# A one-core decoder layer: PSUM banks shared out anew, normalisation on ScalarE, fewer scratch writes

## The edit

The one exp pair goes. There are two max pairs, used in turn, and exp scores claim one of the four shared banks for each half of a step, as do the two halves of `rq`. The normalisations of layernorms 1 and 2 move from VectorE to ScalarE (`out = x * rstd + shift`, with the shift prepared on GpSimd), and so does the scaling of the context's attention. The scratch has its terms next to each other, so that one DMA writes a part to all of its terms from a repeated source: five writes of queries and three of keys a batch, issued part by part. The down projection keeps the weights' high and low parts side by side in `dn_both` and multiplies both in one matmul of 512 columns; VectorE then adds the two halves. The loads of the memory matrix go from ScalarE's queue to SyncE's, and TensorE begins with 14 transposes of the identity instead of 10. All orders are new.

```diff
-    EXP_PAIRS, MAX_PAIRS, SHARED_BANKS = 1, 1, 4
+    MAX_PAIRS, SHARED_BANKS = 2, 4
...
-    q_scratch = nc.dram_tensor("q_scratch", [B, G * HP * HH, TERMS, DH, S], bf16, kind="Internal").ap()
+    q_scratch = nc.dram_tensor("q_scratch", [B, G * HP * HH, DH, TERMS, S], bf16, kind="Internal").ap()
...
-        exp_pair = [bank_pair(f"exp_pair{i}") for i in range(EXP_PAIRS)]
         max_pair = [bank_pair(f"max_pair{i}") for i in range(MAX_PAIRS)]
...
+            "exp": lambda n: (sems["probs_ready"], HH * (n[0] * SUB + n[1]) + n[2] + 1),
+            "rq": lambda n: (sems["rq_high"], 1) if n == (0, 1) else (sems["rq_low"], max(2 * n[0] + n[1], 1)),
...
+            elif key[0] == "exp":
+                in_turn += [("exp", (*key[1], hh)) for hh in range(HH)]
+            elif key[0] == "rq":
+                in_turn += [("rq", (key[1], g)) for g in range(G2)]
...
                 if stage == "qw":
...
+                    b, part = n
+                    sp.wait_ge((sems["q_high"], sems["q_mid"], sems["q_low"])[part], b + 1)
+                    to = q_scratch[b].rearrange("(c h) d n t -> c (h d) n t", c=CC)
+                    copies = len(range(TERMS)[Q_TERMS[part]])
+                    if copies == 1:
+                        sp.dma_start(to[:, :, Q_TERMS[part].start].rearrange("c p t -> p c t"), q_parts[:, part])\
+                            .then_inc(q_written[b], 16)
+                    else:
+                        for c in range(CC):
+                            sp.dma_start(to[c, :, Q_TERMS[part]],
+                                         q_parts[:, part, c, :].unsqueeze(1).broadcast_to([P, copies, S]))\
+                                .then_inc(q_written[b], 16)
...
             def inverse_root(i, b):
                 pool.wait_ge(moments_ready[i], b + 1)
                 step(pool.tensor_scalar(rstd[:, i, b], moments[:, i, b, :, 1:2], EPS, 1.0, ALU.add, ALU.mult))
+                if i == 2:
+                    pool.tensor_tensor(rstd[:, i, b], rstd[:, i, b], half[:, :, :], ALU.pow).then_inc(rstd_ready[i], 1)
+                    return
+                pool.tensor_scalar(shift[:, i, b], moments[:, i, b, :, 0:1], -1.0, None, ALU.mult)\
+                    .then_inc(shift_ready[i], 1)
                 pool.tensor_tensor(rstd[:, i, b], rstd[:, i, b], half[:, :, :], ALU.pow).then_inc(rstd_ready[i], 1)
+                pool.wait_ge(shift_ready[i], 2 * b + 1)
+                pool.wait_ge(rstd_ready[i], b + 1)
+                pool.tensor_tensor(shift[:, i, b], shift[:, i, b], rstd[:, i, b], ALU.mult).then_inc(shift_ready[i], 1)
...
+            def normalise(to, src, done, i, b):
+                act.wait_ge(rstd_ready[i], b + 1)
+                act.wait_ge(shift_ready[i], 2 * (b + 1))
+                for t in range(ST):
+                    act.activation(to[:, t], src[:, t], ACT.Identity, scale=rstd[:, i, b, t], bias=shift[:, i, b, t])\
+                        .then_inc(done, 1)
...
+                if stage == "xattn":
+                    act.wait_ge(sems["energy_rec"], n + 1)
+                    for t in range(ST):
+                        act.activation(energy[:, t], energy[:, t], ACT.Copy, scale=energy_stat[:, n, 2, t:t + 1])\
+                            .then_inc(sems["xattn_ready"], 1)
...
-            keep_busy(10)
+            keep_busy(14)
...
                     for hh in range(HH):
-                        if k >= EXP_PAIRS:
-                            pe.wait_ge(sems["probs_ready"], HH * (k - EXP_PAIRS) + hh + 1)
+                        ps, _ = claim("exp", (u, i, hh))
                         rows = slice(HALF * hh, HALF * hh + ROWS + MROWS)
-                        pe.matmul(exp_pair[k % EXP_PAIRS][:, hh * 512:(hh + 1) * 512],
+                        pe.matmul(ps[:, :],
...
-                        for m, (yy, w) in enumerate(((y_hi, dn_hi), (y_hi, dn_lo), (y_lo, dn_hi))):
-                            last = pe.matmul(ps[:, 0:D], yy[:, f, t * P:(t + 1) * P], w[:, f, :],
-                                             start=(f, m) == (0, 0), stop=(f, m) == (FC - 1, 2))
+                        if f > 0:
+                            pe.matmul(ps[:, 0:D], y_lo[:, f, t * P:(t + 1) * P], dn_both[:, f, 0], start=False, stop=False)
+                        last = pe.matmul(ps[:, :], y_hi[:, f, t * P:(t + 1) * P],
+                                         dn_both[:, f].rearrange("p k d -> p (k d)"), start=f == 0, stop=f == FC - 1)
+                        if f == 0:
+                            pe.matmul(ps[:, 0:D], y_lo[:, f, t * P:(t + 1) * P], dn_both[:, f, 0], start=False, stop=False)
...
-                    dve.tensor_tensor(pre3[:, t], ps[:, 0:D], x2b[:, t], ALU.add).then_inc(sems["down_added"], 1)
+                    step(dve.tensor_tensor(pre3[:, t], ps[:, 0:D], x2b[:, t], ALU.add))
+                    dve.tensor_tensor(pre3[:, t], ps[:, D:2 * D], pre3[:, t], ALU.add).then_inc(sems["down_added"], 1)
```

More of the change, by code:

```diff
@@ L38 @@
[L38 to L52, removed]
@@ L53 @@
-<cross:3 cross:3 <down:2.0 down:2.0 <down:2.1 x2T:3 down:2.1 <up:3.0 up:3.0 <up:3.1 up:3.1 <up:3.2 up:3.2 <up:3.3
-up:3.3 <down:3.0 <down:3.1 down:3.0 down:3.1
+BANK_ORDER = """
[3 rows of a table added]
+"""
+BANK_ORDER = """
[5 rows of a table added]
+"""
+BANK_ORDER = """
[5 rows of a table added]
+"""
+PE_ORDER = """
+wkvT:0 xT:0 kv:0 wqT:0 <q:0 q:0 ctxT:0 ctxT:1 xwT:0 xT:1 rk:0 rq:0 xq:0 max:0.0 max:0.1 rq:1 rq:2 max:0.2 mem:0.0
+mem:0.1 <q:1 max:0.3 max:1.0 rq:3 q:1 loraT:0 max:1.1 vt:0 loraT:1 xk:0 max:1.2 xq:1 kv:1 xT:2 energy:0 maxT:0
+max:1.3 mem:1.0 loraT:2 xT:3 max:2.0 vt:1 mem:1.1 energy:1 kv:2 xattnT:0 <q:2 max:2.1 maxT:1 max:2.2 exp:0.0 q:2
@@ L198, in build_decoder @@
         rstd = sb("rstd", [P, 3, B, ST, 1], fp32)
+        shift = sb("shift", [P, 2, B, ST, 1], fp32)
         half = sb("half", [P, ST, 1], fp32)
@@ L317, in build_decoder @@
         rstd_ready = [sem(f"rstd_ready{i + 1}") for i in range(3)]
+        shift_ready = [sem(f"shift_ready{i + 1}") for i in range(2)]
         stored = sem("stored")
@@ L345, in build_decoder @@
             bank_of[key], before_in[key] = int(i), holder.get(i)
-            use_of[key] = (use_of[holder[i]] if i in holder else 0) + (key[0] != "pv")
+            use_of[key] = (use_of[holder[i]] if i in holder else 0) + (key[0] not in ("pv", "exp", "rq"))
             holder[i] = key
@@ L605, in _ @@
                         .then_inc(sems["xT_ready"], 1)
-                if stage == "xT" and n == 0:
+                if stage == "mix":
                     act.wait_ge(sems["ld_weight"], 16)
@@ L854, in _ @@
                             for g in range(G2):
+                                if (c, part) == (0, 0):
+                                    to.append(claim(stage, (n, g))[0])
                                 rows = slice(HALF * g + QUARTER * (hp // 2), HALF * g + QUARTER * (hp // 2 + 1))
-                                last = pe.matmul(exp_pair[0][:, (g * CC + c) * S:(g * CC + c + 1) * S],
+                                last = pe.matmul(to[g][:, c * S:(c + 1) * S],
                                                  sel_q[rows, hp % 2, part], q_parts[rows, part, c, :],
@@ L1177, in _ @@
                     dve.wait_ge(sems["energy_exp"], ST * (n + 1))
-                    step(dve.reciprocal(energy_stat[:, n, 2, :], energy_stat[:, n, 1, :]))
-                    for t in range(ST):
-                        dve.tensor_scalar(energy[:, t], energy[:, t], energy_stat[:, n, 2, t:t + 1], None, ALU.mult)\
-                            .then_inc(sems["xattn_ready"], 1)
+                    dve.reciprocal(energy_stat[:, n, 2, :], energy_stat[:, n, 1, :]).then_inc(sems["energy_rec"], 1)
                 if stage == "up_l":
```

222 lines of the change are left out of this document (112 added, 110 removed), and 22 rows, old and new, of the table BANK_ORDER.

## What the kernel has to compute

```python
def _layernorm(x, axis=-1, eps=1e-05):
    return (x - mean) / sqrt(var + eps)

# 1. attention: 4 query groups x 8 heads of width 8, keys and values shared by the groups
q, k, v = x @ Wq.T, x @ Wk.T, x @ Wv.T            # 256, 64 and 64 wide
probs = softmax(einsum('bsqhd,bthd->bqhst', q, k) / sqrt(8))
a_dot = einsum('bqhst,bthd->bsqhd', probs, v)
a_mem = elu(q) @ memory / (elu(q) @ memory_norm)
x = _layernorm(x + a_dot * (1 - w) + a_mem * w)   # w = sigmoid(memory_weight)
# 2. mixing by a context
att = softmax((ctx @ Wq2.T + bq) @ (ctx @ Wk2.T + bk).T)
x = _layernorm(x + einsum('bln,bmn->blm', x, att))
# 3. feed forward, 1024 wide, weights of 4 bits with scales, plus low-rank terms
h = relu(x @ w_up + b_up + x @ up_a @ up_b)
x = _layernorm(x + h @ w_down + b_down + h @ down_a @ down_b)
```

## The kernel as it stood

| | us |
|---|---|
| median of 3 runs (lowest, highest) | 214.23 (213.57, 214.78) |
| the profiled execution | 214.26 |
| its span, first to last instruction | 212.1 |
| busy: TensorE, VectorE, ScalarE, GpSimd | 193.0, 160.4, 136.2, 89.3 |
| mean granted TensorE clock | 0.981 |

### Profiler output for the unedited kernel

The page is one execution under the profiler, slowest core; times in us unless marked ns, Lnnn a source line. Parts: engine busy times, 40 slices in busy tenths (PEclk is TensorE's granted clock), DMA queues, the critical chain, the costliest instruction groups (busy, mean ns, idle before and its releaser), DMA issues.

```text
span 212.1 us, 4193 instructions
## 1 busy us (share of the span) xinstructions
PE 193.0 (91%) x1432; PEld 118.4 (56%) x1432; DVE 160.4 (76%) x274; ACT 136.2 (64%) x299; POOL 89.3 (42%) x153
## 2 busy tenths in 40 slices
PE   4899997499889999999989997999999999999990
PEld 4675653255235455335326834764456658998990
DVE  6229899979999999999999788577962227735763
ACT  0537757637687888778686986667789873641510
POOL 8003968843560140141300466016318440876813
PEclk9999999759999999999999999999999999999998
DMA  6786723437131109242700000000100000001001
GB/s 186 154 173 187 160 69 99 115 89 128 25 90 40 32 14 180 53 104 57 168 5 2 1 3 0 2 4 2 49 5 3 0 3 2 0 5 49 25 25 49
DMA packets 24392, 12.51 MB, mean 59 GB/s; under 512 B 6644, under 2 KB 24244, under 8 KB 24372
## 3 DMA queue, kind: packets, MB, share of 16 engines
q1 hardware_dynamic: 23748, 12.09, 23.9%
q10 hardware_dynamic: 624, 0.17, 0.3%
HBM read 8.08 MB, written 4.00 MB: 57 GB/s over the span
## 4 chain that ended last, share of the span: by engine, by line
PE 50%; DVE 30%; issue 10%; POOL 3%; ACT 3%; ACTq 2%; POOLq 0%; DVEq 0%
DVE maxes L1212 15%; PE shared L1049 9%; PE shared L1063 8%; PE shared L1004 8%; PE exp_pair L987 5%; PE shared L774 5%; PE max_pair L964 4%; DVE arena_b L1105 3%; PE shared L825 2%; PE shared L888 2%; PE shared L1033 2%; PE shared L869 1%; DVE early L1186 1%; PE exp_pair L856 1%; PE shared L816 1%
## 5 line engine op out<-in xcount | busy, mean ns | idle before, releaser
L1212 DVE TENSOR_REDUCE maxes<-max_pair 128x4 f32<-128x1024 f32 x64 | 77.9, 1217 | 11.7 <-PE max_pair L964 11.5
L720 ACT ACTIVATE probs<-exp_pair 128x512 f32<-128x512 f32 x128 | 69.6, 601 | 22.9 <-PE exp_pair L987 22.2
L1004 PE MATMUL shared<-probs,V 128*32 128x512 f32 x256 | 32.8, 602 | 0.0
L964 PE MATMUL max_pair<-KT,QT 48*128 48x256 bf16 x256 | 25.6, 277 | 7.3 <-DVE maxes L1212 7.1
L987 PE MATMUL exp_pair<-QT,KT 50*128 50x512 bf16 x128 | 28.5, 389 | 0.6 <-ACT probs L720 0.3
L537 POOL CAST max_parts<-maxes 128x16 bf16<-128x16 f32 x16 | 3.6, 226 | 45.8 <-DVE maxes L1212 45.6
L964 PEld LDWEIGHTS max_pair<-KT,QT 48*128 48x128 bf16 x256 | 9.0, 95 | 23.1 <-DVE maxes L1212 16.5
L987 PEld LDWEIGHTS exp_pair<-QT,KT 50*128 50x128 bf16 x128 | 7.4, 93 | 24.1 <-ACT probs L720 15.8
L577 POOL TENSOR_TENSOR y_lo<-arena_b,y_hi 128x512 fp32r<-128x512 f32 x12 | 15.7, 1314 | 11.6 <-ACT y_hi L759 11.6
L1049 PE MATMUL shared<-x_hi,up_hi 128*128 128x256 f32 x64 | 19.3, 301 | 0.1
L1063 PE MATMUL shared<-dn_hi,y_hi 128*128 128x256 f32 x64 | 19.1, 299 | 0.0
(11 more groups left out here) (150 smaller groups left out, 378.8 us busy)
## 6 DMA issues: line engine op xcount, KB each, us to landing
q_scratch<-arena_b SPq DMA_DIRECT2D x36, 64.0 KB, 2.1
QT<-q_scratch SPq DMA_DIRECT2D x24, 96.0 KB, 3.1
xs<-in_x SPq DMA_DIRECT2D x4, 256.0 KB, 3.2
early<-in_L_ffn_w_down_q SPq DMA_DIRECT2D x4, 256.0 KB, 5.9
early<-in_L_ffn_w_up_q SPq DMA_DIRECT2D x4, 256.0 KB, 6.4
out<-arena_b SPq DMA_DIRECT2D x8, 128.0 KB, 1.7
k_scratch<-arena_b SPq DMA_DIRECT2D x18, 32.0 KB
KT<-k_scratch SPq DMA_DIRECT2D x6, 96.0 KB, 2.4
```

The costliest lines, as they stand in the source:

```text
L720: act.activation(probs[:, (h % RING) * QP * HH + g * HH + hh], exp_pair[k % EXP_PAIRS][:, hh * 512:(hh + 1) * 512], ACT.Exp, scale=SCALE)\
L964: last = pe.matmul(max_pair[k % MAX_PAIRS][:, (hh * QQ + q) * S:(hh * QQ + q + 1) * S], QT[rows, b, hp, QQ * g + q, t * P:(t + 1) * P], KT ...
L1004: last = pe.matmul(ps[j * VC:(j + 1) * VC, :], V[:, b, t, head], probs[:, (h % RING) * QP * HH + g * HH + hh], start=i == 0, stop=i == HH ...
L1212: dve.tensor_reduce(maxes[:, u % 2, :, QQ * g:QQ * (g + 1), t], max_pair[k % MAX_PAIRS][:, :].rearrange("p (h q t) -> p h q t", h=HH, q=QQ ...
```

## Measured

The edit saved 5.0% of the run time.

The changed kernel takes 203.37 us (median of four runs, 202.70 to 205.83) against 213.90 for the kernel before on the same chip: a ratio of 0.950 with an interval of 0.943 to 0.957. The forecast was 207.7, so the direction is right and the size is 4.3 us short. The time lies outside the forecast's own 205 to 210.5, inside the whole range of 201 to 215, and nearest to rival 1 (202.5). Ratios here leave disturbed executions out, so one can differ a little from the quotient of two medians.

The account below looks back on a forecast made before the run. VectorE was taken to set the pace up to about 119 us, TensorE after. From 214.26 us, -8.7 + 0.5 - 0.8 + 0.46 + 2.0 = -6.54 gave 207.7 us; forecast 205 to 210.5, whole range 201 to 215.

Parts of the forecast that it names:

- rival 1: TensorE fills all its early holes, its clock stays up and banks cost nothing: 202.5 us, chance 0.18.
- VectorE's relief, -8.7: Up to about 119 us, normalisations, energy scaling and waits leave VectorE, 9.15 us together; taken as 8.7 us faster.
- row writes have no term: SyncE's queue: fewer row writes, 6.4 us less per batch, get no term but make the 8.7 us gain reachable.
- lower bound: Smallest gain put down for relieving VectorE in the early stretch: only the waits go, 3.0 us.
- Front, 0: At the start, moved loads and four more warming transposes could win 0 to 1.0 us; taken as 0.
- Shared banks, +2.0: Exp scores on four shared banks stop TensorE's queue 0.03 us at each of 64 stages: 2.0 us slower.
- Rival 3: Exp claims on shared banks stop TensorE 0.20 us a stage, slower than before: 218.5 us, chance 0.13.
- Shift, +0.5: GpSimd's shift before each normalisation delays the last batch's way to the final matmuls: 0.5 us slower.
- upper bound: Largest cost put down for GpSimd's shift: 1.0 us, if GpSimd is late with y_lo as well.
- Merged down, -0.8: Down projection: two matmuls sharing a weight load become one of 512 columns, 0.0125 us a pair, 0.8 us faster.
- second add, +0.46: Each down result needs a second VectorE addition; the last comes after TensorE's end and costs 0.46 us.
- Rival 2: The relief is unused because TensorE is already full; only VectorE's early waits go: 213.4 us, chance 0.12.

Follow-up runs that it names:

- The run on the kernel before: The kernel before with the two inner layer norms and the energy scaling moved to ScalarE, all else old: 220.57 us, ratio 1.030.
- room alone, in the old order: The kernel before with layer norms and energy scaling on ScalarE, and the transposes of those rows one to four stages later in TensorE's order: 224.14 us, ratio 1.048.

## Afterwards

### Why the prediction was right in sign and short in size

**VectorE's relief, -8.7.** Right in size by subtraction; no run measures it alone. VectorE, above 98% busy from 50 to 108 in the earlier trace rows, is at 95 to 98% now; the last max matmul starts at 142.9 instead of 158.1. The span fell by 10.4; the front is 2.3 of it, banks, merge and shift gave back 0.4 + 0.4 + 0.3 (below), so about 9.2 are left for it. Of its parts one was measured: putting layer norms and energy scaling back costs 4.7 us, where the forecast has 1.74 + 4.4 = 6.1 for them. The rest is left for the pair, the banks and the orders together. The remark that the row writes have no term but make this reachable was borne out in the new queue, where 18 writes cost some 5 to 6 us; in the old queue 8 gave nothing. The shorter queue came out near its estimate: in SyncE's timeline the 18 writes of batch 1 took 9.6 us and the 8 took 4.5, 5.1 less and not 6.4.

What the step got wrong is its lower bound. It said that at worst only the waits go, 3.0 us. The run on the kernel before shows a loss of 6.3: moved work isn't only freed time on the engine it leaves, it is also a longer way (statistics, shift on GpSimd, ScalarE's queue, transposition), and TensorE in a fixed order stands at the end of that way. The changed kernel doesn't pay this: TensorE hardly idles in front of these transposes, its order has other work there. Why that order fits is argued, not shown; room alone, in the old order, made the time longer still (224.14 us). Whether the second pair or the order around it does that can't be separated here: the order with one pair takes 251 us, and the old order with two pairs wasn't run.

**Front, 0.** This step failed. The bound of 0 to 1.0 looked at one projection; the lower level lay on the matmuls from the weights' transposes into the q projection (the clock rose at 12.9 us before, at 4.5 after), and they set when the first max score can come. Worth 2.3 us in the profile, 2.4 and 2.9 in the two runs that change the transposes alone, as long as the upper level comes (below). That it came in the profiled execution is in part luck: with 14 transposes two of eight profiles have the late front.

**Shared banks, +2.0.** Mis-sized: 0.4 us, 0.006 per exp stage instead of 0.03. Rival 3 fell with it. The bank-cycling failure of the Trainium skill, "TensorE: Matmul & The Clock Gate" (A second HAM failure mode: psum-queue depth-cycling), is not in this trace; the fall of the clock at 45.4 us lies behind a stall for GpSimd. Front and banks together are 3.9 of the 4.3 us that were missing.

**Shift, +0.5, and ScalarE.** TensorE idles 0.30 us from 170 to 182 (11.70 of 12 busy), all of it in front of one matmul of the down projection:

```profile
179.34 0.39 PE L1118 MATMUL shared<-dn_both,y_lo 128*128 128x256 f32 x1 [0.30 <-POOL y_lo L615]
```

The transposes behind the second normalisation do not wait. So the term is about 0.3, and by the way of which the forecast spoke for its upper bound: GpSimd, with the root and the shift in its queue, is late with `y_lo`. The groups by line (count, busy, mean ns, idle before):

```profile
L1119 PE MATMUL shared<-dn_both,y_hi 128*128 128x512 f32 x64 | 23.3, 403 | 0.0
...
L626 ACT ACTIVATE arena_b<-arena_b,shift,rstd 128x256 f32<-128x256 f32 x16 | 8.8, 605 | 9.4 <-POOL shift L513 9.4
```

A normalisation on ScalarE takes 605 ns, not the 485 that I used. The estimate from the Trainium skill, "ScalarE: Activation LUTs" (What ACT_TABLE_LOAD costs), 585 ns, was nearer. That ScalarE waits 9.4 us for the shift costs TensorE nothing that shows here, where the same wait in the old order cost 6.4.

**Merged down, -0.8, second add, +0.46.** The forecast put a 512-column matmul at 0.235 us. In the last down stage one starts and the next matmul follows 0.24 later; then come the last two adds, 0.46 us apart:

```profile
194.69 0.40 PE L1119 MATMUL shared<-dn_both,y_hi 128*128 128x512 f32 x1
...
194.93 0.28 PE L1118 MATMUL shared<-dn_both,y_lo 128*128 128x256 f32 x1
...
196.26 0.42 DVE L1325 TENSOR_TENSOR arena_b<-shared,arena_b 128x256 f32<-128x256 f32 x1
...
196.72 0.42 DVE L1326 TENSOR_TENSOR arena_b<-shared,arena_b 128x256 f32<-128x256 f32 x1
```

So 64 x 0.007 = 0.45 us are saved and 0.46 paid, and from the first down matmul to the end the run without the merge was 0.4 us shorter. The second add came out as put down, the merge gave little over half of its 0.8, and the net is 0 to +0.4 instead of -0.34.

**The rivals.** Rival 1 gave the nearest time with only part of its mechanism, which is luck: holes of 5.14 us and 1.7 us lost to half clock are still there, and the front, which it left out, made up for them in part. Rival 2 is out: TensorE's idle time from 27 to 130 fell by 4.2 us, and the time with it.

### What to carry to other kernels

Work moved off a full engine is not worth its time by itself: in the old order TensorE stood in front of what now came by a longer way, and room in front of the transposes only moved the stalls on. Price the way, not only the time, and let the lower bound be a loss. Which of pair, banks and orders made the move pay here is not shown. Parts of a planned schedule don't add up: 8 row writes were worth some 5 to 6 us in one queue and 0 in the other, the layer norms +4.7 and -6.3. Before undone parts are compared, look where each profile's first common milestone lies, and what the clock's record shows ahead of the edit and behind it, so that another clock level isn't booked to the edit.
